# Destination degrees from run lengths in the aggregation, and a last stage with longer lags, pairs, 48 places for x1 and GpSimd additions

## The diff under test

In the aggregation the fourth gather (dinv of the destination) is gone. Before the loop, the degree of every edge's destination is computed from the run lengths (two scans over a 40 x 128 copy of `goes_on`, a scan over the tiles' carries, four small transposes on TensorE, a root on ScalarE and a refinement on VectorE); only the last edge of a run is used later. In the finish, ScalarE handles the root of tile k-8 in pairs and the normalisation of tile k-11 (before: k-4 and k-6), 6 copies come ahead (before 4), the statistics' ring has 8 places (before 4), VectorE's small operations are done for two tiles at once, and x1 has 12 homes of 4 tiles (before 8). The scale is read from PSUM, so 7 banks are left for the sums (before 8). For three tiles in eight GpSimd adds x1 to the scaled u, and TensorE leaves out its x1 product.

```diff
-                    rows_of(g.dinv_table, dinv_dst[:, t, :], t, 4).then_inc(x_in[s], 16)
...
-                            act.wait_ge(x_in[2 * s + q], 3 * landed(j, s, 0, 2))
+                            act.wait_ge(x_in[2 * s + q], 2 * landed(j, s, 0, 2))
...
+                sp.dma_start(g.goes_flat[:], g.goes_row[0:1, 0:EP].rearrange("a (t p) -> (a t) p", p=P)).then_inc(stored, 16)
...
+                v.tensor_tensor_scan(count[:, 0, :], g.goes_flat[:], g.ones[0:ET, :], 0.0, ALU.mult, ALU.add).then_inc(deg_step, 1)
+                v.tensor_tensor_scan(count[:, 1, :], g.goes_flat[:], g.ones[0:ET, :], 1.0, ALU.mult, ALU.mult).then_inc(deg_step, 1)
...
+                then(v.reciprocal(y, deg[:, 1, :]))
...
+                v.tensor_tensor(dinv_dst[:], y, half, ALU.mult).then_inc(deg_step, 1)
...
+                pe.wait_ge(deg_step, DEGREES)
...
-    RM = 4
-    AHEAD = 4
+    RM = 8
+    AHEAD = 6
+    PAIR, NORM = 8, 11
...
-            return ps[(j + 3) % 8][:]
+            return sum_banks[j % 7][:]
+        def by_pool(j):
+            return j % 8 in (1, 4, 6)
...
+                for i in range(6, HOMES):
+                    load_x1(nc, g, i)
...
+                for k in range(NT + 5):
+                    if k < NT:
+                        pool.wait_ge(u_ok, k + 1)
+                        wait(pool, us_ok, k - R + 1)
+                        nc.gpsimd.indirect_dma_start(out=u(k), ...)
+                    j = k - 5
+                    if j >= 0 and by_pool(j):
+                        pool.wait_ge(us_ok, j + 1)
+                        nc.gpsimd.tensor_tensor(u(j), u(j), x1(j), ALU.add).then_inc(add_ok, 1)
...
-                    wait(pe, norm_ok, j - 7)
+                    wait(pe, norm_ok, j - 6)
                     pe.matmul(bank(j), ones_r[:], shift[:], start=True, stop=False)
-                    pe.wait_ge(u_ok, j + 1)
-                    pe.matmul(bank(j), g.ident[:], x1(j), start=False, stop=False)
-                    pe.wait_ge(us_ok, j + 1)
+                    if by_pool(j):
+                        pe.wait_ge(add_ok, pool_adds(j))
+                    else:
+                        pe.wait_ge(u_ok, j + 1)
+                        pe.matmul(bank(j), g.ident[:], x1(j), start=False, stop=False)
+                        pe.wait_ge(us_ok, j + 1)
                     pe.matmul(bank(j), g.ident[:], u(j), start=False, stop=True).then_inc(sum_ok, 1)
...
-                for k in range(3, NT + 6):
-                    j = k - 3
+                for k in range(NT + 6):
+                    j = k
                     if j < NT:
                         dve.wait_ge(u_in[j % R], u_before[j % R] + 16 * (j // R + 1))
                         v.tensor_tensor(u(j), u(j), scale[:], ALU.mult).then_inc(us_ok, 1)
```

More of the change, by code:

```diff
@@ L50 @@
 LATER = 2 * (NW - 1)
+HOMES = 12
 def wait(eng, sem, count):
@@ L93, in load_x1 @@
     n = min(4, NT - 4 * i)
-    to = g.x1_homes[i % 8][:, 0:n * D].rearrange("p (t d) -> p t d", t=n)
-    nc.sync.dma_start(to, g.x1_table[4 * i * P:(4 * i + n) * P, :].rearrange("(t p) d -> p t d", p=P)).then_inc(g.node_in[i % 8], 16)
+    to = g.x1_homes[i % HOMES][:, 0:n * D].rearrange("p (t d) -> p t d", t=n)
+    nc.sync.dma_start(to, g.x1_table[4 * i * P:(4 * i + n) * P, :].rearrange("(t p) d -> p t d", p=P)).then_inc((g.node_in + g.x1_out)[i % HOMES], 16)
 class Shared:
@@ L154, in gnn_kernel @@
         g.last_edge = sb(whole, "last_edge", [P, NT], I32)
-        g.edge_idx = sb(whole, "edge_idx", [P, ET, 5], I32)
+        g.edge_idx = sb(whole, "edge_idx", [P, ET, 4], I32)
         g.is_last = sb(whole, "is_last", [P, ET])
@@ L178, in gnn_kernel @@
             g.goes_on = sb(early, "goes_on", [P, EP], BF16)
+            g.goes_flat = sb(early, "goes_flat", [ET, P], BF16)
             g.sb, g.sem, g.banks, g.w, g.product = sb, sem, banks, w, product
@@ L266, in _ @@
                 sp.wait_ge(const_in, 32)
-                sp.wait_ge(stored, 64)
+                sp.wait_ge(stored, 80)
             @block.scalar
@@ L398, in _ @@
                 v.tensor_copy(g.edge_idx[:, :, 3], cols_s[:, 0, :])
-                v.scalar_tensor_tensor(g.edge_idx[:, :, 4], low[:, 0, :], float(NT), high[:, 0, :], ALU.mult, ALU.add)
                 dve.wait_ge(hist_ok, 1)
@@ L435, in aggregate_stage @@
         dinv_src = sb(ctx, "dinv_src", [P, R, 1])
-        dinv_dst = sb(ctx, "dinv_dst", [P, ET, 1])
+        dinv_dst = sb(ctx, "dinv_dst", [P, ET])
+        count = sb(ctx, "run_count", [ET, 2, P])
+        carried = sb(ctx, "count_carried", [1, ET + 1])
+        whole = sb(ctx, "count_goes_through", [1, ET])
+        carry = sb(ctx, "count_carry", [ET, 1])
+        deg = sb(ctx, "dst_degree", [P, 4, ET])
         ea_hi = sb(ctx, "ea_hi", [P, 2, K, BE], F32R)
@@ L452, in aggregate_stage @@
         r_mm, part_ok, part_out = sem("edge_part_in_psum"), sem("edge_part_ready"), sem("edge_part_out")
+        deg_step = sem("dst_degree_step")
+        RUNS, ENDS, CARRIED, CARRY_TURNED, COUNTED, TURNED, DEGREES, ROOTS, DINV_DST = 2, 4, 5, 6, 7, 8, 9, 10, 11
         w_in = [sem(f"weights_in{s}") for s in range(2)]
@@ L475, in _ @@
                     rows_of(g.dinv_table, dinv_src[:, s, :], t, 2).then_inc(x_in[s], 16)
-                    rows_of(g.dinv_table, dinv_dst[:, t, :], t, 4).then_inc(x_in[s], 16)
             @block.scalar
             def _(act):
+                act.wait_ge(deg_step, DEGREES)
+                nc.scalar.activation(deg[:, 1, :], deg[:, 0, :], ACT.Sqrt).then_inc(deg_step, 1)
                 def step(j, s, on):
@@ L501, in step @@
                             wait(act, row_out[q], 16 * (j - 1))
-                            nc.scalar.activation(sums[:, q, :], ps_back[q][:], ACT.Copy, scale=dinv_dst[:, bass.ds(2 * (j - 1) + q, 1), :].rearrange("p t c -> p (t c)")).then_inc(row_ok, 1)
+                            if isinstance(j, int) and j == 1:
+                                act.wait_ge(deg_step, DINV_DST)
+                            nc.scalar.activation(sums[:, q, :], ps_back[q][:], ACT.Copy, scale=dinv_dst[:, bass.ds(2 * (j - 1) + q, 1)]).then_inc(row_ok, 1)
                     if on(0, LATER):
@@ L510, in _, with then @@
                 v = nc.vector
+                steps = g.steps
+                def then(ins):
+                    steps[0] += 1
+                    ins.then_inc(g.step_v, 1)
+                    dve.wait_ge(g.step_v, steps[0])
+                v.memset(carried[:, 0:1], 0.0)
+                v.tensor_tensor_scan(count[:, 0, :], g.goes_flat[:], g.ones[0:ET, :], 0.0, ALU.mult, ALU.add).then_inc(deg_step, 1)
+                v.tensor_tensor_scan(count[:, 1, :], g.goes_flat[:], g.ones[0:ET, :], 1.0, ALU.mult, ALU.mult).then_inc(deg_step, 1)
+                dve.wait_ge(deg_step, ENDS)
+                then(v.tensor_copy(whole[:], ps_back[1][0:1, 0:ET]))
+                v.tensor_tensor_scan(carried[:, 1:], whole[:], ps_back[0][0:1, 0:ET], 0.0, ALU.mult, ALU.add).then_inc(deg_step, 1)
+                dve.wait_ge(deg_step, CARRY_TURNED)
+                then(v.tensor_copy(carry[:], ps_back[0][0:ET, 0:1]))
+                v.scalar_tensor_tensor(count[:, 0, :], count[:, 1, :], carry[:, 0:1], count[:, 0, :], ALU.mult, ALU.add).then_inc(deg_step, 1)
+                dve.wait_ge(deg_step, TURNED)
+                v.tensor_scalar(deg[:, 0, :], ps_back[1][:, 0:ET], 1.0, None, ALU.add).then_inc(deg_step, 1)
+                dve.wait_ge(deg_step, ROOTS)
+                y, half = deg[:, 2, :], deg[:, 3, :]
+                then(v.reciprocal(y, deg[:, 1, :]))
+                then(v.tensor_tensor(half, y, y, ALU.mult))
+                then(v.tensor_tensor(half, half, deg[:, 0, :], ALU.mult))
+                then(v.tensor_scalar(half, half, -0.5, 1.5, ALU.mult, ALU.add))
+                v.tensor_tensor(dinv_dst[:], y, half, ALU.mult).then_inc(deg_step, 1)
                 def step(j, s, on):
@@ L536, in _ @@
             def _(pe):
+                pe.wait_ge(deg_step, RUNS)
+                for i in range(2):
+                    pe.transpose(ps_back[i][0:1, 0:ET], count[:, i, P - 1:P], g.ident[0:ET, 0:ET]).then_inc(deg_step, 1)
+                pe.wait_ge(deg_step, CARRIED)
+                pe.transpose(ps_back[0][0:ET, 0:1], carried[:, 0:ET], g.ident[0:1, 0:1]).then_inc(deg_step, 1)
+                pe.wait_ge(deg_step, COUNTED)
+                pe.transpose(ps_back[1][:, 0:ET], count[:, 0, :], g.ident[0:ET, 0:ET]).then_inc(deg_step, 1)
+                pe.wait_ge(deg_step, DEGREES)
                 def step(j, s, on):
@@ L625, in node_stage @@
             "node_z_ok", "node_leaky", "node_y_ok", "node_stat", "node_root_ok", "node_scale", "x1_ok"))
-        x1_out = [sem(f"x1_out{s}") for s in range(RY)]
+        x1_out = g.x1_out = [sem(f"x1_out{s}") for s in range(RY)]
         def by_k(row):
@@ L1233, in finish_stage @@
     RY = 8
-    RM = 4
-    AHEAD = 4
+    RM = 8
+    AHEAD = 6
+    PAIR, NORM = 8, 11
     with ExitStack() as ctx:
```

(80 more changed lines are left out.)

## The computation

```python
# layer 0: graph convolution with self loops
deg = segment_sum(ones, dst) ; dinv = rsqrt(deg)          # a self loop on every node: deg = edges in + 1
out = segment_sum((x @ W)[src] * (dinv[src] * dinv[dst])[:, None], dst) + b
x1 = layernorm(x + leaky_relu(out, 0.01))
# layer 1: attention over the edges
r = concat(x1[src], x1[dst], edge_attr) @ Wr.T + br
q, k, v = x1 @ Wq.T + bq, r @ Wk.T + bk, r @ Wv.T + bv
attn = softmax of (q[dst] . k / 8) per head over the edges of one destination
out = x1 + segment_sum(v * attn, dst) @ Wo.T + bo
out = (out - mean over nodes) * rsqrt(var over nodes + 1e-5) * gamma + beta
result = layernorm(x1 + out)
```

## Baseline

| what | value |
|---|---|
| time, median of 3 | 1536.49 us |
| profiled execution: time / span | 1538.9 us / 1537.1 us |
| granted TensorE clock, mean | 0.95 |
| busy: PE / DVE / ACT / POOL | 1365.4 / 1104.1 / 611.4 / 828.3 us |
| 100 to 200 us (aggregation): PE / DVE / ACT / POOL | 85.16 / 54.14 / 58.41 / 77.14 us |
| the same: clock, DMA share, GB/s | 0.95, 0.72, 239 |
| 1340 us to the end (finish): PE / DVE / ACT / POOL | 167.85 / 132.83 / 114.61 / 81.01 us of 197 |
| the same: clock, DMA share, GB/s | 0.94, 0.63, 206 |
| in the finish, from 1345 us on: GpSimd waits for ScalarE's copy | 88.9 us, 52 times |
| the same: VectorE's scaling waits for the gather | 35.9 us, 15 times |

### One profiled run, no edit

The page is one execution under the profiler, slowest core; times in us unless marked ns, Lnnn a source line. Parts: engine busy times, 40 slices in busy tenths (PEclk is TensorE's granted clock), DMA queues, the critical chain, the costliest instruction groups (busy, mean ns, idle before and its releaser), DMA issues. The chain is left out here.

```text
span 1537.1 us, 25199 instructions
## 1 busy us (share of the span) xinstructions
PE 1365.4 (89%) x7928; PEld 1148.8 (75%) x7928; DVE 1104.1 (72%) x2041; ACT 611.4 (40%) x1155; POOL 828.3 (54%) x814
## 2 busy tenths in 40 slices
PE   1788886999999939999999999999999996388798
PEld 1788785888877829999999999999999985243344
DVE  4454543688888842678888888888888887465677
ACT  1465553455555531322332322322223331255566
POOL 2777773566666543465555555555565542333444
PEclk8798998999999969999999999999999997698999
DMA  3577765576666542344444554544444435657764
GB/s 123 188 259 238 238 206 202 175 225 217 221 218 225 199 137 76 97 131 130 130 135 131 137 137 140 152 140 123 123 123 123 126 108 189 197 180 238 251 192 162
DMA packets 124328, 259.00 MB, mean 168 GB/s; under 512 B 22089, under 2 KB 22537, under 8 KB 124144
## 3 DMA queue, kind: packets, MB, share of 16 engines
q1 hardware_dynamic: 92528, 176.89, 36.4%
q0 software_dynamic: 31200, 80.40, 17.1%
q10 hardware_dynamic: 544, 1.05, 0.2%
HBM read 198.24 MB, written 73.61 MB: 177 GB/s over the span
## 5 line engine op out<-in xcount | busy, mean ns | idle before, releaser
L173 PE MATMUL pse<-w_lo,w_hi 128*128 128x256 f32 (+1 forms) x1440 | 467.2, 324 | 25.4 <-DVE w_lo L1106 20.4
L174 PE MATMUL pse<-w_hi,w_lo 128*128 128x256 f32 (+1 forms) x1440 | 462.7, 321 | 0.0
L175 PE MATMUL pse<-w_hi 128*128 128x256 f32 (+1 forms) x1440 | 462.5, 321 | 0.0
L173 PEld LDWEIGHTS pse<-w_lo,w_hi 128*128 128x128 f32 x1440 | 277.6, 193 | 46.3 <-issue 21.4
L175 PEld LDWEIGHTS pse<-w_hi 128*128 128x128 f32 x1440 | 277.2, 192 | 20.2
L174 PEld LDWEIGHTS pse<-w_hi,w_lo 128*128 128x128 f32 x1440 | 277.7, 193 | 18.8
L937 POOL TENSOR_TENSOR acc_x<-acc_x,node_rows 128x512 f32<-128x512 f32 (+1 forms) x79 | 125.5, 1588 | 76.4 <-DMA node_rows<-x_table 71.8
L663 POOL TENSOR_TENSOR node_y<-node_z,node_x 128x512 f32<-128x512 f32 x79 | 101.9, 1290 | 100.0 <-issue 79.5
L1308 POOL DMA_INDIRECT rows_over_w_lo<-msg_table,last_edge x79 | 85.0, 1076 | 111.0 <-ACT rows_over_w_lo L1340 97.0
L528 DVE TENSOR_TENSOR_SCAN run<-goes_on,run,psa 128x128 f32<-128x128 f32 (+1 forms) x156 | 62.2, 461 | 93.5 <-PE psa L560 89.1
L174 PE MATMUL psn<-w_hi,agg_lo 128*128 128x512 f32 x316 | 125.3, 396 | 0.0
(11 more groups left out here) (198 smaller groups left out, 2932.5 us busy)
## 6 DMA issues: line engine op xcount, KB each, us to landing
coef_all<-coef_table SPq DMA_DIRECT2D x40, 512.0 KB, 6.9
node_x<-in_x SPq DMA_DIRECT2D x79, 256.0 KB, 2.8
x_table<-node_x SPq DMA_DIRECT2D x79, 256.0 KB, 2.0
node_rows<-x_table SPq DMA_DIRECT2D x79, 256.0 KB, 7.2
rows_over_w_hi<-x_table SPq DMA_DIRECT2D x12, 1024.0 KB, 6.6
edge_part<-part SPq DMA_DIRECT2D x20, 512.0 KB, 3.7
sum_table<-sums SPq DMA_DIRECT2D x40, 256.0 KB, 4.5
part_in<-edge_part SPq DMA_DIRECT2D x20, 512.0 KB
```

The lines of the kernel that those rows point to most:

```text
L173: pe.matmul(to, left[0], right[1], start=first, stop=False)
L174: pe.matmul(to, left[1], right[0], start=False, stop=False)
L175: return pe.matmul(to, left[0], right[0], start=False, stop=last)
```

## A guess before measuring

GpSimd's gather issue bounds the old aggregation, TensorE the new one; in the finish GpSimd becomes fullest. 1536.5 less 27 us (aggregation) and 31 us (finish) gives 1478 us, range 1456 to 1503 us.

## Measured

Change in run time: -3.2%.

The changed kernel took 1488.04 us (median of 4 runs, 1486.24 to 1490.75) beside 1537.83 us for the kernel before: a ratio of 0.9677, 95% interval 0.9653 to 0.9701, or 49.8 us less. The forecast was 1478 us with a range of 1456 to 1503 us.

What follows compares the result with a forecast made beforehand.

Steps and rivals of the forecast that it cites:

- two terms: Aggregation and finish: 27 us net gained in the first, 31 us in the second.
- The aggregation: Aggregation loop: without the fourth gather TensorE replaces GpSimd as limit, 10.0 to 8.5 us per pair, 27 us net gained.
- new chain of small steps: Ahead of the aggregation loop: the small steps cost about 3 us of the 30 us gained.
- The finish: Last stage, 79 tiles: 2.43 to 2.02 us per tile, GpSimd fullest, about 192 to 160 us, 32 us gained.
- the circle of copy, gather and scaling: Finish: gather waits for ScalarE's copy, scaling waits 35.9 us for the gather; longer lags open this.
- The prediction's risk: DMA holds aggregation at 10 us per pair, slowed additions the finish at 2.6 per tile: about 1550 us; slower: chance 0.03.

## Looking back

### Why the prediction was right in its sum and wrong in its two terms

The main cause of the gain is that the fourth gather of the aggregation is gone. Without it, and with the old finish, the kernel takes 1501.66 us instead of 1538.4; with a spare gather of the same size put back into the changed kernel, for which nothing waits, it takes 1526.73 us instead of 1488.04. GpSimd issues one indirect DMA per 1.25 us, and four per edge tile, a few of them held up (see the last section), set 5.12 us per tile; three leave the pace to TensorE at 4.14 us, as leaving out one more gather brought it only to 4.03 us. The spare gather, which nobody waits for and which costs all of it, shows that it is not the waiting for a landing. That it is the issue is read from the trace before, where GpSimd's gathers stand 0.30 us apart and wait for nothing else.

**The aggregation: right mechanism, term too small.** The forecast had GpSimd's issue as the old limit and TensorE as the new one. It took 1.5 us per pair from the pace, and 3 us off for the new chain of small steps: 27 us net. Measured were 36 to 37. Three sizes were off. The old pace was 10.25 us per pair (199.8 us for 39 tiles), not 10.0 as in the stretch that was read. The new pace was 8.27 us, not 8.5, and that this came so near is partly luck, as 8.5 was 7.9 us for TensorE and 0.6 us for the DMA engines. TensorE itself needs 8.37 us per pair in the steady stretch, with three gathers per tile as with two: the 7.9 us took one wait of 2.09 us off the 10.0, although the table of the kernel before has TensorE busy for 85.16 of 100 us. And the DMA engines, busy for 0.72 of the time before, were no brake: they carried 331 GB/s at a share of 0.98 in a stretch with TensorE 19.73 us busy of 20. Finally, the degree chain cost nothing: it ends at 36.6 us in VectorE's timeline, while the first scaled tile, which has to wait for its gathers anyway, starts at 41.6 us (before: 42.9).

**The finish: the step that failed.** The forecast said that longer lags open the circle of copy, gather and scaling, that the additions relieve TensorE, and that GpSimd then sets about 2.02 us per tile, for a gain of 32 us. The first part held: VectorE no longer waits for gathers at all, where it waited 35.9 us, and GpSimd's wait for ScalarE's copies fell from 88.9 to 41.2 us. The second did not: the stage ran at 2.19 us per tile and gained 12 to 14 us. The prediction's risk had GpSimd's additions slowed beside VectorE. It was the other way round: each addition took 1.26 to 1.29 us, and one tiny VectorE operation was held until the addition's end. `fin_bias` reads two tensors from SBUF; it took 27.1 us for 39 instructions that take 0.14 us each when free, so 21.6 us were holding. Of the 39, 17 were held, and each of these ended 0.02 to 0.04 us behind the end of an addition. All normalisations wait for it, and behind them on ScalarE stand the copies that let the next gathers start. With `fin_bias` made from one tensor and a pointer scalar, and nothing else changed, no such operation took over 0.214 us, the pace was 2.02 us per tile and the kernel took 1474.46 us. So the holdups are 13.6 us of the 17 to 18 us that the finish gained less than forecast; the rest is not split further. That 2.02 us is the very figure forecast is luck in part: it stood on GpSimd as the fullest engine at 1.94 us per tile (its own terms add up to 15.3 us per eight tiles, 1.91 us each). The gathers took 1.00 us, not 1.08, and the additions 1.28, not 1.42, which makes an estimated (8 x 1.30 + 3 x 1.28) / 8 = 1.78 us per tile for GpSimd, and in that kernel it still waited 26.1 us for ScalarE's copies while TensorE waited 22.8 us for the additions.

The Trainium skill describes this in "SBUF — State Buffer", section "Who interferes with whom": a VectorE instruction with two SBUF inputs contends with a GpSimd instruction that reads SBUF, one with at most one SBUF input outside the two-port modes does not, and whichever issues first holds the shared ports for its whole instruction while the other is blocked. The traces agree with the first two: `scalar_tensor_tensor` on two SBUF tensors lasted up to 1.99 us, while the scaling, which reads its scale from PSUM, kept 0.65 us beside the additions. On the order of issue the records are less plain: the held operation's recorded start was up to 0.7 us ahead of the addition's and it still ended behind it.

**The additions do not pay at all.** Without them the kernel took 1471.67 us, at 1.97 us per tile. They cost 16.4 us with the held operation, and without it 2.8 us, which is hardly clear of the noise. The two matmuls saved in three tiles of eight are real, but GpSimd's addition stands in line behind a gather, and TensorE waited 22.8 us for it even when nothing on VectorE was held. What made the finish faster was the rest: lags, pairs, more homes for x1, the earlier copies and the scale in PSUM, which together brought it from 2.35 to 1.97 us per tile; how much each of them gives was not tried.

In sum, the time came within 10 us of the forecast because the aggregation gave about 10 us more and the finish 17 to 18 us less than forecast.

### What to carry to other kernels

Count GpSimd's indirect DMAs: here each took 1.25 us of its queue even when it moved 128 numbers, so a value that can be computed on an idle engine ahead of the loop is worth more than its bytes say, until the next engine is full. Before moving work to GpSimd, list VectorE's operations that read two tensors from SBUF in that stretch, the tiny ones too, and ask who waits for them; give them a PSUM operand or a pointer scalar, or leave the work where it was. GpSimd's gathers can be held by such operations as well, so count these too. Where a change has two parts, forecast and measure each by its own landmarks: here the errors of the two had opposite signs and hid in the total.

### What the runs showed of the hardware that was not expected

- A `scalar_tensor_tensor` on 128x2 numbers, free at 0.14 us, was held by GpSimd's additions. The 11 that began 0.2 to 0.7 us ahead of an addition, while GpSimd was still issuing a gather, took 1.50 to 1.99 us, and the 6 that began during one took 0.32 to 0.77 us. With an indirect DMA alone on GpSimd (no additions at all) it never took over 0.161 us. A `tensor_scalar` with a pointer scalar on 128x1 stayed at 0.195 to 0.214 us in the middle of an addition.
- It also goes the other way: a VectorE operation on two SBUF tensors held up GpSimd's gathers. In the aggregation, 11 gathers of the kernel before and 12 of the changed one that began during `w_lo` (a `tensor_tensor` on 128x1024 numbers, 1.20 us) took 1.00 to 2.00 us and ended 0.81 to 0.86 us behind its end, where all others from 40 us on took 0.94 to 0.95 us. In the kernel before these holds add up to 6.9 us, and its 40 gathers of source rows start over 201.7 us in place of 39 x 5.00 = 195. In the changed kernel they left GpSimd almost no slack: six gathers at 1.25 us and one hold of 0.88 us are 8.38 us per pair. In the old finish the 32 gathers that began during the scaling took 1.01 to 1.48 us; with the scale read from PSUM the 26 that did so took 0.99 to 1.01. What these holds cost the kernels was not tried. One case in the changed kernel (start, duration, engine, line, operation, idle before); `w_lo` ends at 103.46 us and the gather at 104.27:

```profile
102.25 1.21 DVE L571 TENSOR_TENSOR w_lo<-w_stage_later,w_hi 128x1024 f32 x1
```

```profile
102.45 1.82 POOL L476 DMA_INDIRECT dinv_src<-dinv_table,edge_idx  x1 [0.30 <-issue]
```

- `bn_stats`, `bn_aggr` and the reciprocal, with one tensor input each, kept their durations beside the additions (at most 0.701, 0.184 and 0.163 us).
- The DMA engines went to a share of 0.98 and 331 GB/s in the aggregation while TensorE was 19.73 us busy of 20.
